# Eight of 32 columns of a blockwise substitution solved on POOL, the rest on DVE; factors transposed at the head of the step

## What was changed

The first eight columns (one of the two chains) are solved by POOL, cut in four parts around its other work; DVE solves the columns from 8 on, with the stages from s = 8. DVE's transpose of `lin` into `lt` moves from before the solve to the head of the step, behind the first statistics, and its subtractions into `rhs` move from s = 1 and 4 to before the solve. DVE waits for POOL's last subtraction before it transposes `xi`.

```diff
@@ block.vector
+            def turn_factors(i):
+                b5.wait_emptied(dve, i - 1, "A1")
+                b6.wait_emptied(dve, i - 1, "A1")
+                dve.transpose(lt[:, :, :], lin[:, :, :]).then_inc(s_lt, 1)
...
                         dve.bn_aggr(mv[g][:, 0:2], stats[g][:, :]).then_inc(s_var1, 1)
+                    if live[1]:
+                        turn_factors(i)
...
-                    b5.wait_emptied(dve, i - 1, "A1")
-                    b6.wait_emptied(dve, i - 1, "A1")
-                    dve.transpose(lt[:, :, :], lin[:, :, :]).then_inc(s_lt, 1)
+                    if not live[0]:
+                        turn_factors(i)
+                    if live[2]:
+                        for g in pair:
+                            subtract(i, par, g)
                     dve.wait_ge(s_lt, i)
                     dve.wait_ge(s_xi, i)
-                    done = [None, None]
-                    for s in range(B - 1):
...
+                    done = None
+                    for s in range(CB, B - 1):
+                        n, m = B - 1 - s, s + 1 - CB
+                        to = prod[:, 1, 0:n * m].rearrange("p (r c) -> p r c", r=n)
+                        if done is not None:
+                            chain.wait_for(done)
+                        chain(dve.tensor_tensor(to, lt[:, s, s + 1:B][:, :, None].broadcast_to([128, n, m]),
+                                                xi[:, s, CB:s + 1][:, None, :].broadcast_to([128, n, m]), ALU.mult))
+                        made = chain.n
                         if s in MASK and live[0]:
                             hide(i, par, MASK.index(s))
-                        if s in SUBTRACT and live[2]:
-                            subtract(i, par, SUBTRACT.index(s))
...
+                        chain.wait_for(made)
+                        chain(dve.tensor_tensor(xi[:, s + 1:B, CB:s + 1], xi[:, s + 1:B, CB:s + 1], to, ALU.subtract))
+                        done = chain.n
+                    dve.wait_ge(s_psol, i * POOLED)
                     chain.wait()
@@ block.gpsimd
+            def solve(i, steps):
+                for s in steps:
+                    n, m = B - 1 - s, min(s + 1, CB)
+                    to = prod[:, 0, 0:n * m].rearrange("p (r c) -> p r c", r=n)
+                    at = (i - 1) * POOLED + 2 * s
+                    if s:
+                        pool.wait_ge(s_psol, at)
+                    pool.tensor_tensor(to, lt[:, s, s + 1:B][:, :, None].broadcast_to([128, n, m]),
+                                       xi[:, s, 0:m][:, None, :].broadcast_to([128, n, m]), ALU.mult
+                                       ).then_inc(s_psol, 1)
+                    pool.wait_ge(s_psol, at + 1)
+                    pool.tensor_tensor(xi[:, s + 1:B, 0:m], xi[:, s + 1:B, 0:m], to, ALU.subtract
+                                       ).then_inc(s_psol, 1)
...
                     pool.tensor_copy(xi[:, :, :], xid[:, :, :]).then_inc(s_xi, 1)
+                parts = (range(0, 8), range(8, 14), range(14, 19), range(19, B - 1))
+                if live[1]:
+                    pool.wait_ge(s_lt, i)
+                    pool.wait_ge(s_xi, i)
+                    solve(i, parts[0])
                 if live[0]:
                     for g in pair:
                         pool.wait_ge(s_blog, i * 2 + g + 1)
                         pool.tensor_tensor(sbeta[g][:, :], sbeta[g][:, :], bcut[g][:, 1, :], ALU.subtract
                                            ).then_inc(s_bsum, 1)
+                        if live[1]:
+                            solve(i, parts[1 + g])
                         pool.wait_ge(s_cc, i * 2 + g + 1)
...
+                if live[1]:
+                    for part in parts[3:] if live[0] else parts[1:]:
+                        solve(i, part)
```

More of the change, by code:

```diff
@@ L549, in attention_setup @@
         ZEROED = 2 * TURN + 7
+        CB = B // 4
+        POOLED = 2 * (B - 1)
+        s_psol = sem("pool_solved")
         k_stored = [sem(f"k_stored{g}") for g in pair]
@@ L833, in _ @@
         def _(dve):
-            MASK, SUBTRACT = (24, 26), (1, 4)
+            MASK = (24, 26)
             dve.wait_ge(s_zeroed, ZEROED)
-            CB = B // 4
             PER = 2 * (3 + 2 * 4) + 2 * 6
-            SOLVE = 2 * (B - 1) + 2 * (B - 1 - CB)
+            SOLVE = 2 * (B - 1 - CB)
             def subtract(i, par, g):
```

## The computation

```python
def fw_step(W, inp):
    qt, kt, vt, bt = inp
    v_old = jnp.einsum('bhij,bhj->bhi', W, kt)
    W = W + (bt * (vt - v_old))[..., :, None] * kt[..., None, :]
    z = jnp.einsum('bhij,bhj->bhi', W, qt)
    return (W, z)
_, z = jax.lax.scan(fw_step, W0, (q, k, v, beta))
```

## Baseline

| | |
|---|---|
| time, median of 3 runs | 4964.23 us (4959.25 to 4969.92) |
| profiled execution: time, span | 4965.97 us, 4964.1 us |
| busy over the span: DVE, PE, ACT, POOL | 3341.4, 3147.0, 1599.9, 1206.5 us |
| busy from 380 to 2440 us: DVE, PE, ACT, POOL | 1623.49, 1371.90, 1009.50, 327.46 us |
| granted TensorE clock from 380 to 2440 us | 0.76 |
| solve on DVE (products L932, subtractions L942) | 411.1 and 415.3 us in 1728 operations each |

### One profiled run, no edit

One profiled execution on the slowest core, in us unless ns is written; L12 is line 12 of the kernel. 1 busy time (PEld: TensorE's weight loads), 2 busy tenths in 40 slices (PEclk: granted clock), 3 DMA queues, 4 the chain that ended last, 5 costly groups with the idle time before them and its releaser, 6 DMA issues. The chain is left out here.

```text
span 4964.1 us, 142423 instructions
## 1 busy us (share of the span) xinstructions
PE 3147.0 (63%) x54865; PEld 2203.0 (44%) x54865; DVE 3341.4 (67%) x9566; ACT 1599.9 (32%) x4149; POOL 1206.5 (24%) x1203
## 2 busy tenths in 40 slices
PE   2225666666666666666456677777556677777662
PEld 1103555555555555555445444444244444444351
DVE  4666888888787777777445666666445666666566
ACT  2224544445444444555332221111132221111131
POOL 3332111111111111111101333444301333344300
PEclk6556777777777777777656999999857999999995
DMA  1000101111111111111430000000330000000231
GB/s 31 12 4 13 28 26 29 26 28 29 30 29 27 30 29 28 30 29 29 121 75 21 21 19 15 15 15 13 106 66 23 19 19 15 15 15 13 64 108 33
DMA packets 130353, 161.36 MB, mean 33 GB/s; under 512 B 17537, under 2 KB 94033, under 8 KB 128689
## 3 DMA queue, kind: packets, MB, share of 16 engines
q1 hardware_dynamic: 129712, 152.41, 11.4%
HBM read 76.92 MB, written 75.43 MB: 31 GB/s over the span
## 5 line engine op out<-in xcount | busy, mean ns | idle before, releaser
L1301 POOL TENSOR_TENSOR yprod<-ys,coef 128x512 f32<-128x512 f32 (+2 forms) x704 | 724.1, 1057 | 1485.0 <-ACT coef L1196 1485.0
L1158 PE MATMUL hsum<-yprod,fold 128*32 128x128 f32 x17408 | 742.1, 294 | 389.4 <-DVE yprod L1238 389.4
L1238 DVE TENSOR_TENSOR yprod<-ys,dots 128x512 f32<-128x512 f32 (+3 forms) x1472 | 900.9, 679 | 56.9 <-ACT coef L1196 27.4
L1134 PE MATMUL xdots<-ks,qstat 128*32 128x8 f32 (+31 forms) x8192 | 605.5, 449 | 259.2 <-ACT qstat L1192 227.0
L1158 PEld LDWEIGHTS hsum<-yprod,fold 128*32 128x32 f32 x17408 | 456.5, 115 | 683.4 <-DVE yprod L1238 619.0
L1268 DVE TENSOR_TENSOR xmask<-xdots,own 128x8 f32<-128x8 f32 (+56 forms) x512 | 219.5, 429 | 666.2 <-PE xdots L1134 664.7
L1134 PEld LDWEIGHTS xdots<-ks,qstat 128*32 128x32 f32 x8192 | 256.7, 132 | 505.6 <-ACT qstat L1192 264.0
L942 DVE TENSOR_TENSOR xi<-xi,prod 128x31 f32<-128x31 f32 (+26 forms) x1728 | 415.3, 272 | 11.4 <-DVE xi L942 2.5
L932 DVE TENSOR_TENSOR prod<-lt,xi 128x31 f32<-128x31 f32 (+26 forms) x1728 | 411.1, 270 | 16.5 <-POOL xi L983 6.6
L1192 ACT ACTIVATE qstat<-dots 64x128 f32<-64x128 f32 x512 | 196.6, 384 | 690.6 <-PE dots L1118 684.2
L565 PE MATMUL bank<-rhs,xexp 64*64 64x64 f32 x8192 | 319.9, 246 | 89.9 <-POOL xexp L977 66.2
(11 more groups left out here) (198 smaller groups left out, 4944.0 us busy)
## 6 DMA issues: line engine op xcount, KB each, us to landing
k_scr<-rT SPq DMA_DIRECT2D x64, 256.0 KB, 2.0
y_scr<-yf SPq DMA_DIRECT2D x128, 128.0 KB, 2.3
z_scr<-zf SPq DMA_DIRECT2D x128, 128.0 KB, 2.3
ks<-k_scr SPq DMA_DIRECT2D x8, 2048.0 KB, 14.5
zring<-z_scr SPq DMA_DIRECT2D x128, 128.0 KB, 2.1
z_scr<-hring SPq DMA_DIRECT2D x128, 128.0 KB, 1.7
hrows<-z_scr SPq DMA_DIRECT2D x126, 128.0 KB, 2.6
ys<-y_scr SPq DMA_DIRECT2D x32, 384.0 KB, 13.7
```

The costliest lines, as they stand in the source:

```text
L1134: ins = pe.matmul(xb[g][xh][32 * xt:32 * xt + 32, 0:8 * n], qs[g][:, at:at + 32], ks[:, :, x, 2 * g:2 * g + 2, 0:n], start=not odd, stop=b ...
L1158: ins = pe.matmul(ac[g][32 * q:32 * q + 32, 0:2 * D], fold4[:, rows_of(t + 1, m) // 32 - 1, :], yp[g][m % SLOTS][:, 2 * D * q:2 * D * q + ...
L1238: dve.tensor_tensor(yp[g][m % SLOTS][rows, :].rearrange("p (q r d) -> p q r d", q=4, r=2), ys[rows, :, m, 2 * g:2 * g + 2, :], dots_of(g)[ ...
L1301: pool.tensor_tensor(yp[g][m % SLOTS][rows, :].rearrange("p (q r d) -> p q r d", q=4, r=2), ys[rows, :, m, 2 * g:2 * g + 2, :], scale[:, : ...
```

## On the chip

Change in run time: -3.1%.

The changed kernel takes 4816.67 us (median of 4 runs, 4808.27 to 4818.59) against 4967.07 us; the ratio is 0.9692, 95% interval 0.967 to 0.9715. It is faster by about 150 us. The profiled execution took 4808.27 us, with a span of 4806.4 us.

What follows compares the result with a forecast made beforehand. In the second stage DVE is busiest, but a loop through all engines sets the order. 4.9 - 1.0 = 3.9 us a step, times 32, is about 124 us, giving 4840 us; 8 times in 10 between 4795 and 4920.

Steps and rivals of the forecast that it cites:

- PE is let go 4.9 us earlier a step: Second stage, transposes of `kt`: released after direct subtractions of 2.56 us instead of 7.5 us, so PE starts about 4.9 us earlier.
- The transpose of the factors costs nothing in the head: Head of a second-stage step: the 1.25 us transpose fits into DVE's 4.43 us wait for ACT, so it adds nothing.
- The rest of the loop keeps its length: Second-stage loop outside the earlier PE start: no change counted beyond the 1 us taken off; the sum was 4.9 - 1.0.
- 1 us a step for hindrance between POOL and DVE: Second stage: engines hinder each other, as when a 31-element DVE product took 0.88 us beside `kt`; 1 us a step deducted.
- POOL's part fits into its idle time: Second stage: POOL's 62 solve operations take 23 us, 35 us with gaps, while it idles most of a step.

## Review

### Why the prediction was right, and where its size was off

The main cause is the order of work, not the load: DVE's four subtractions into `rhs`, which empty the PSUM banks that PE needs for its next transposes, now come before DVE's substitution and not inside it. The kernel before with this move alone, DVE still solving all columns, took 4786.3 us against 4978.77 (ratio 0.9615); the changed kernel with the subtractions put back into the substitution took 4984.84 us (ratio 1.0013), as long as before.

- **PE is let go 4.9 us earlier a step.** This was the main term: with the subtractions done at once, PE starts its transposes of `kt` sooner. Right: from the step's last scales (`cc`) to these transposes it took 7.71 us and now takes 3.10, so 4.61 us. The last subtraction waits another 0.5 us for PE's own product, which the sum had left out.
- **The transpose of the factors costs nothing in the head.** Right. It falls into DVE's wait for ACT, which still shows 3.67 us behind it. Moving it as well as the subtractions, with POOL solving nothing, took 4791.61 us (ratio 0.9632, 0.9613 to 0.965): no difference that can be told from the subtractions alone (0.9615, 0.9597 to 0.9634).
- **The rest of the loop keeps its length.** This is the step that failed, though in the good direction: the sum had no term for it. From the transposes of `kt` to the next step's first copy the loop fell by another 1.55 us, from 20.87 to 19.32. PE's granted clock is the reason that the rows show: after 6 us of idling PE ran the transposes at its lower level (1.2 GHz, 0.50 of full speed, 2.82 us for the first twelve), after 0.8 us at the full one (2.4 GHz, 1.00, 1.53 us). With the subtractions put back into the substitution, the idle time and the lower level came back, and this part of the loop took 20.64 us; in the changed kernel and in the three others that have the subtractions first it took 19.3 to 19.4. The Trainium skill, in "TensorE: Matmul & The Clock Gate", Part 1, says that the gate is set by how busy PE has been of late; the trace agrees, with those two levels.
- **1 us a step for hindrance between POOL and DVE.** Right in size, wrong in place. The 1 us was a guess that no row had priced, so that it came out is partly luck. The loss lies in DVE's head of the step: 0.45 + 0.50 us a step from its first operations on `rstd` to the last normalised row `yn`, and from there to the softmaxes. Small operations on SBUF became longer there: each `yn`, for which PE waits, took 495 ns beside POOL's substitution and 347 with that left out. I had expected the loss where both substitute at the same time; there DVE lost 1.5 us a step, but it only waited that much less for PE's masked products afterwards.
- **POOL's part fits into its idle time.** Right: 398.0 + 359.6 us busy over 32 steps is 23.7 us a step (23 were estimated), and it ended 11 us before DVE's part in the step shown. But it was not needed: that DVE had slack was read from its wait for ACT, and the same slack was wide enough for the eight columns to stay on DVE. POOL's part is a cost: with both moves and all columns on DVE the ratio was 0.9632, with eight columns on POOL 0.9692, so about 30 us are lost.

Together: -4.61 - 1.55 + 0.16 + 0.45 + 0.50 - 0.09 = -5.14 us a step, where 3.9 were forecast, and -150 us in all against -124. The steps at the two ends of the stage gain less than that: in the profiled executions the whole stage became 160 us shorter and the third stage 2 us longer.

### What to carry to other kernels

Before moving work from a busy engine to an idle one, look at what others wait for in it: here the operations that released PE sat behind substitution stages that PE did not need yet, and putting them first gave the whole gain without moving any work. A busy engine that also shows a regular wait in every step may not be the bound: here what DVE was relieved of came back as a longer wait (for PE's masked products 1.8 us a step before, and 8.9 with POOL's part but the subtractions left inside the substitution). When a change does two things, time each alone: here one gave 3.9% and the other took back about 0.6%.

### What the runs showed of the hardware

- DVE operations with two inputs in SBUF were held up while POOL made `kt`: in the kernel with the subtractions put back, two of them took 0.97 and 0.88 us for 44 elements, and 0.20 with POOL quiet. Both ended within 0.1 us after one of POOL's three operations on `kt`. Operations with one input in PSUM were not held up: the subtractions into `rhs` took 680 ns before and 678 in the changed kernel, where POOL worked beside them. The Trainium skill, in "SBUF — State Buffer", section "Who interferes with whom", says that a DVE instruction with two SBUF inputs contends with a POOL instruction that reads SBUF; these numbers agree.
- An operation with one SBUF tensor and two scalars per partition as inputs, and its output in SBUF, was hit as well: `yn`, 128 elements, took 347 ns on average before the change and 495 after; with POOL's substitution left out it took 347 again. In the records DVE's operations grow and POOL's `kt` does not: it took 1042 ns before and after.
- POOL's small dependent operations took 0.24 us for a product of 31 elements and 0.52 for one of 192, about 1.7 ns an element, and followed each other after some 0.08 us. A DVE product of 192 took 0.36 us in the kernel before.
